# Part of the coefficient chain moved from POOL to DVE, the third W block turned ahead of the kernel sums, and a new order of the first Toeplitz loads

## The chip, the core and the metric

One core of one Trainium2 chip runs the kernel. The metric is device time in microseconds (us). Engines: PE is TensorE, DVE VectorE, ACT ScalarE, POOL GpSimd; SP issues the DMAs here.

## What is computed

x is (128, 32, 512): batch, channel h, position l. Two residual layers follow each other, in fp32:

```python
# layer 0: a diagonal state-space convolution along l, lengths per batch entry
dt = exp(log_dt); A = -exp(log_A_real) + 1j * A_imag; dtA = A * dt[:, None]
Cs = (C[..., 0] + 1j * C[..., 1]) * (exp(dtA) - 1.0) / A
K  = 2.0 * einsum('hn,hnl->hl', Cs, exp(dtA[:, :, None] * arange(L))).real
x  = x + mask * (causal_convolution(x * mask, K) + x * mask * D)
# layer 1: a gated MLP, 512 -> 1376 -> 512, each product with a rank-16 adapter chosen per batch entry
gate = x @ W_gate.T + 0.5 * B_gate[idx] @ (A_gate[idx] @ x);  up = likewise
x = x + (silu(gate) * up) @ W_down.T + 0.5 * B_down[idx] @ (A_down[idx] @ (silu(gate) * up))
```

The causal convolution is done as a product with a Toeplitz matrix of K.

## The kernel before

**Layout.** A tile is four channels by 128 batch entries, so there are eight tiles. All weights stay in SBUF after a preparation that runs once. Products keep fp32 accuracy by splitting each operand into a rounded high and a low part (ACT writes `_hi`, DVE the rest `_lo`) and adding three matmuls (`product`, L1458 to L1460). The 1376 features are split into eleven blocks fc = 0 to 10 (fc 0 is short, 96 wide). "W block" here means one fc: W_gate, W_up, W_down and A_down of its features, called its four kinds.

**Turning a W block.** SP loads the four kinds into `stage`, where two blocks have room, so a load of fc waits until PE has turned fc - 2 (`load_turn`). PE turns each kind by transposes into four PSUM banks (`turn`, L1432: 12 of 128x128 and one of 128x80, so 13), each kind waiting until the bank's previous content was moved. ACT moves the results into `wg_all` and `wd_all` (`move`, L797, L798); from block `solo` on, DVE moves the last two kinds (`move_late`, L1125, L1126).

**The preparation around the change.** (a) Coefficients: POOL works out Cs and 1/A in small steps on 32 partitions (`coefficients`, L186 to L742), each waiting for the step before it. ACT and DVE make the wave tables `trig` and `mags` beside it; DVE multiplies them in two wave products (L1097, L1100). PE turns the packed coefficients (L1440), DVE copies them (L1103), multiplies (L1106) and sums into `g_fac` (L1108). (b) Kernel sums: 16 fp32 matmul records on PE (L1450) give K in two PSUM banks; ACT and DVE copy them into `k_sb`, DVE adds D, SP stores the rows of K to DRAM (L609) and reads them back as Toeplitz tiles `toep` (L583). (c) After that a list of steps, `plan`, sets the order on PE, ACT and DVE alike; each engine walks the list and does its own part of each step.

The steps of `plan`: K copies the sums. W turns a W block. B n (n = 0 to 17) turns a piece of the adapters' B matrices (L1411), and DVE copies it out for even n, ACT for odd n. From n = 8 on all B use one bank (`td`), so B n waits for the copy of B n-1. O and P put a B matrix in order on ACT and DVE. V masks a channel of x on DVE (L1325), U turns it on PE and splits it (`uT_hi` on ACT, L845; `uT_lo` on DVE, L1154). A turns the adapters' A. T splits a Toeplitz tile (`th` on ACT, L852; `tl` on DVE, L1159). C is the Toeplitz product on PE, twelve matmuls; D masks its result and adds x on DVE (L1169, L1172). X turns the new x and splits it. S splits the first two blocks of `wg_all`. F and R wait. Then PE makes the low-rank product of the adapters (`lora_in`), DVE masks it (L1185), and the first tile's gates follow.

**What is loaded when.** SP issues in program order, and a wait in it holds all later issues: blocks 0 and 1, the adapters, `resid` (the first tile's x, 1 MB), a row of zeros for K's padding, blocks 2 and 3, then, once K is ready, the four stores of K, block 4, two Toeplitz tiles, block 5, two more Toeplitz tiles, the rest. `EARLY = 2` says that blocks 0 and 1 are turned ahead of the kernel sums.

Of the kernel before, what the change touches and what calls it, by code (L numbers as in the profile page):

```python
# [11 lines left out]
ALU = mybir.AluOpType  # L12
# [3 lines left out]
P = 128  # L16
B, H, L = 128, 32, 512
N = 64
# [27 lines left out]
EARLY = 2  # L46
# [10 lines left out]
SUMMED, ANGLES_E, PACKED_C = 3, 8, 22  # L57
# [18 lines left out]
class Shared:  # L76
# [78 lines left out]
    def gpsimd(self, pool):  # L155
# [32 lines left out]
        pool.tensor_tensor(prm[:, 11:13, :], re_im, re_im, ALU.mult).then_inc(sem("pool_step"), 1)  # L188
        pool.wait_ge(sem("pool_step"), 2)
        pool.tensor_tensor(prm[:, 13, :], prm[:, 11, :], prm[:, 12, :], ALU.add).then_inc(sem("pool_step"), 1)  # L190

    def scalar(self, act):
        sem = self.sem
        act.wait_ge(sem("rates_in"), 48)
        act.activation(self.dt_t[:, :], self.dt_raw[:, :], ACT.Exp).then_inc(sem("rates_exp"), 1)
        act.activation(self.prm[:, 2, :], self.prm[:, 0, :], ACT.Exp).then_inc(sem("rates_exp"), 1)

# [51 lines left out]
class Variant:  # L249
# [14 lines left out]
    def __init__(self, nc, ctx, sem, args, common, groups, ht, stacked):  # L264
# [123 lines left out]
        if stacked:  # L388
# [4 lines left out]
            def conv(j):  # L393
                return [("C", j), ("D", j)]

            self.plan = [("O", 0), ("P", 0), ("K",)] + blocks(0, 2) + [w[0], ("V", 0), ("V", 1)] + blocks(2, 2) + \
                [("O", 1), ("U", 0), ("U", 1)] + blocks(4, 2) + [("P", 1)] + blocks(6, 2) + \
                [("O", 2), ("A", 0), ("A", 1), w[1], ("P", 2), ("V", 2), ("F",), ("T", 0), ("T", 1)] + \
                conv(0) + blocks(8, 1) + [("U", 2), w[2], ("V", 3)] + blocks(9, 1) + [("T", 2)] + \
                conv(1) + blocks(10, 1) + [("X", 0), ("U", 3), w[3]] + blocks(11, 1) + [("T", 3)] + \  # L400
                conv(2) + blocks(12, 1) + [("X", 1), w[4]] + blocks(13, 1) + \
                conv(3) + blocks(14, 1) + [("X", 2), w[5]] + blocks(15, 1) + [("X", 3), w[6]] + blocks(16, 1) + \
                [w[7], ("S", 1), ("S", 0)] + blocks(17, 1) + [w[8], ("R",)]
        else:
            self.plan = [("K",)] + weights + [("G",), ("R",), ("V", 0)] + \
# [21 lines left out]
        self.PADDED = 3  # L427
        self.CLEARED = 4 if stacked else 0
        self.KERNEL_DMAS = 1 + SUMS
        self.KERNEL_MOVES = 1  # L430
        self.solo = 3 if stacked else FC
# [120 lines left out]
    def sync(self, sp):  # L552
# [57 lines left out]
        load_turn(EARLY + 2, P)  # L610
# [3 lines left out]
        for fc in range(EARLY + 3, FC):  # L614
# [49 lines left out]
    def gpsimd(self, pool):  # L664
# [8 lines left out]
        if self.stacked:  # L673
            pool.memset(self.wd_all[:, 1:FC, L + WROWS + 2 * RANK:], 0.0).then_inc(sem("cleared"), 1)
# [1068 lines left out]
```

## Time and profile before

| what | value |
|---|---|
| median of 3 runs | 1060.94 us (1058.77 to 1061.01) |
| profiled execution | 1060.67 us, span of its instructions 1058.9 us |
| PE busy | 1032.4 us, 97% |
| DVE, ACT, POOL busy | 517.4, 411.0, 71.8 us |
| DMA, share of 16 engines | 10.9% on the one data queue |
| granted TensorE clock, mean | 0.991 |

The profile is of one execution. Times are us from the first instruction. A timeline row is: start, duration, engine, line, operation, output and inputs, how many rows were merged, and in brackets how long the engine was idle before it and what ended that. Durations of PE's matmuls overlap, since they are pipelined. The granted clock is 1.00 at 2.4 GHz and 0.50 at 1.2 GHz. For a DMA the profile gives the time from issue to landing.

### The profile page before, as it was taken

What the parts mean: (1) busy time and instruction counts of PE and PEld (TensorE: products, weight loads), DVE (VectorE), ACT (ScalarE), POOL (GpSimd) and SP (SyncE); (2) the same over time, 40 slices, a digit from 0 to 9 for tenths busy, and PEclk for the clock granted to TensorE, in tenths of its full rate; (3) what the DMA queues carried; (4) which work ended last, traced back from release to release, by engine and by line L of the source; (5) the groups of instructions that cost most, each with busy time, mean ns of one, the idle gap of its engine ahead of it and who ended that gap; (6) DMA issues with size and microseconds to landing.
All of it is one profiled execution on the core that took longest, in us unless ns stands there. A gap on an engine that the chain in (4) does not pass through costs nothing.

```text
span 1058.9 us, 12983 instructions
## 1 busy us (share of the span) xinstructions
PE 1032.4 (97%) x4837; PEld 857.1 (81%) x4837; DVE 517.4 (49%) x707; ACT 411.0 (39%) x611; POOL 71.8 (7%) x94
## 2 busy tenths in 40 slices
PE   5799999999999999999999999999999999999997
PEld 4787888888888888888888888888888888888885
DVE  6674443744446353554436454463445644364333
ACT  4565332642335332453325432353334533253221
POOL 8210000010001000010000100010000100000000
PEclk8899999999999999999999999999999999999999
DMA  7450000111002010020000110020100200000001
GB/s 214 137 166 1 20 21 1 40 40 40 0 0 79 0 40 0 0 79 20 20 0 25 54 40 0 0 79 0 40 0 0 79 20 20 0 0 40 1 1 42
DMA packets 23360, 35.94 MB, mean 34 GB/s; under 512 B 4236, under 2 KB 11208, under 8 KB 22312
## 3 DMA queue, kind: packets, MB, share of 16 engines
q1 hardware_dynamic: 23336, 35.64, 10.9%
q8 instruction: 13, 0.21, 0.1%
q14 instruction: 11, 0.09, 0.0%
HBM read 27.16 MB, written 8.47 MB: 34 GB/s over the span
## 4 chain that ended last, share of the span: by engine, by line
PE 94%; DVE 2%; POOL 2%; ACT 1%; issue 1%; DMA 0%; POOLq 0%; DVEq 0%; ACTq 0%
PE ring L1460 18%; PE ring L1459 18%; PE ring L1458 18%; PE ring L1524 8%; PE down L1460 7%; PE down L1459 7%; PE down L1458 7%; PE td L1459 2%; PE td L1460 2%; PE td L1458 2%; PE ring L1488 1%; PE down L1579 1%; PE ring L1475 1%; PE down L1432 1%; DMA stage<-in_L_cond_W_down 0%
## 5 line engine op out<-in xcount | busy, mean ns | idle before, releaser
L1458 PE MATMUL ring<-xT_hi,wgs_hi 128*128 128x512 f32 x704 | 277.6, 394 | 0.7 <-DVE silu L1268 0.7
L1460 PE MATMUL ring<-xT_hi,wgs_lo 128*128 128x512 f32 x704 | 275.9, 392 | 0.0
L1459 PE MATMUL ring<-xT_lo,wgs_hi 128*128 128x512 f32 x704 | 274.9, 390 | 0.0
L1268 DVE TENSOR_TENSOR silu<-silu,ring 128x512 f32<-128x512 f32 (+1 forms) x88 | 60.4, 686 | 265.5 <-PE ring L1524 260.3
L1458 PEld LDWEIGHTS ring<-xT_hi,wgs_hi 128*128 128x128 f32 x704 | 132.4, 188 | 28.7 <-DVE silu L1268 1.1
L1460 PEld LDWEIGHTS ring<-xT_hi,wgs_lo 128*128 128x128 f32 x704 | 132.2, 188 | 28.3
L1459 PEld LDWEIGHTS ring<-xT_lo,wgs_hi 128*128 128x128 f32 x704 | 132.4, 188 | 27.6
L912 ACT CAST act_hi<-silu 128x512 fp32r<-128x512 f32 (+1 forms) x88 | 54.6, 621 | 257.4 <-DVE silu L1268 257.3
L1458 PE MATMUL down<-wds_hi,act_hi 128*128 128x512 f32 (+1 forms) x352 | 137.7, 391 | 0.0
L1460 PE MATMUL down<-wds_hi,act_lo 128*128 128x512 f32 (+1 forms) x352 | 137.2, 390 | 0.0
L1459 PE MATMUL down<-wds_lo,act_hi 128*128 128x512 f32 (+1 forms) x352 | 137.1, 390 | 0.0
L1140 DVE TENSOR_TENSOR wgs_lo<-wg_all,wgs_hi 128x1024 fp32r<-128x1024 f32 x88 | 107.6, 1224 | 25.5 <-ACT wgs_hi L828 25.2
L906 ACT ACTIVATE silu<-ring 128x512 f32<-128x512 f32 (+1 forms) x88 | 52.6, 598 | 144.7 <-PE ring L1524 142.3
L688 POOL TENSOR_TENSOR u_mask<-x_in,len_mask 128x512 f32<-128x512 f32 x28 | 43.3, 1556 | 802.6 <-DMA x_in<-in_x 802.6
L828 ACT CAST wgs_hi<-wg_all 128x1024 fp32r<-128x1024 f32 x88 | 92.2, 1049 | 0.0
L1291 DVE TENSOR_TENSOR act_lo<-silu,act_hi 128x512 fp32r<-128x512 f32 (+1 forms) x88 | 60.9, 692 | 55.0 <-ACT act_hi L912 55.0
L1145 DVE TENSOR_TENSOR wds_lo<-wd_all,wds_hi 128x640 fp32r<-128x640 f32 x88 | 75.9, 863 | 16.1 <-ACT wds_hi L834 16.1
L834 ACT CAST wds_hi<-wd_all 128x640 fp32r<-128x640 f32 x88 | 64.0, 727 | 37.6 <-PE down L1460 37.4
L1458 PEld LDWEIGHTS down<-wds_hi,act_hi 128*128 128x128 f32 (+1 forms) x352 | 66.2, 188 | 14.1
L1459 PEld LDWEIGHTS down<-wds_lo,act_hi 128*128 128x128 f32 (+1 forms) x352 | 66.1, 188 | 14.0
L1460 PEld LDWEIGHTS down<-wds_hi,act_lo 128*128 128x128 f32 (+1 forms) x352 | 66.1, 188 | 13.8
L1524 PE MATMUL ring<-low_lo,b 128*128 128x512 f32 (+1 forms) x176 | 69.8, 397 | 0.0
(199 smaller groups left out, 1153.3 us busy)
## 6 DMA issues: line engine op xcount, KB each, us to landing
toep<-kernel_rows SPq DMA_DIRECT2D x32, 256.0 KB, 3.6
x_in<-in_x SPq DMA_DIRECT2D x28, 256.0 KB, 3.5
out_x<-resid SPq DMA_DIRECT2D x7, 1024.0 KB, 4.6
stage<-in_L_cond_W_gate SPq DMA_DIRECT2D x10, 256.0 KB, 3.2
stage<-in_L_cond_W_up SPq DMA_DIRECT2D x10, 256.0 KB, 3.9
stage<-in_L_cond_W_down SPq DMA_DIRECT2D x10, 256.0 KB, 4.4
resid<-in_x SPq DMA_DIRECT2D x1, 1024.0 KB, 8.4
out_x<-resid SPq DMA_DIRECT2D x4, 256.0 KB, 2.9
```

Source lines behind the costliest of these rows:

```text
L828: act.copy(self.wgs_hi[:, fc % 2, :], self.wg_all[:, fc, :]).then_inc(sem("wg_hi"), 1)
L834: act.copy(self.wds_hi[:, fc % 2, :], self.wd_all[:, fc, :]).then_inc(sem("wd_hi"), 1)
L906: act.activation(self.silu[0:rows, :], self.bank(t, ("g", fc))[0:rows, 0:self.tok], ACT.Silu)\
L912: act.copy(self.act_hi[0:rows, fc % 2, :], self.silu[0:rows, :]).then_inc(sem("act_hi"), 1)
L1140: dve.tensor_tensor(self.wgs_lo[:, fc % 2, :], self.wg_all[:, fc, :], self.wgs_hi[:, fc % 2, :].bitcast(F32), ALU.subtract).then_inc(sem(" ...
L1145: dve.tensor_tensor(self.wds_lo[:, fc % 2, :], self.wd_all[:, fc, :], self.wds_hi[:, fc % 2, :].bitcast(F32), ALU.subtract).then_inc(sem(" ...
L1268: dve.tensor_tensor(silu, silu, self.bank(t, ("u", fc))[0:features(fc)[1], 0:tok], ALU.mult)\
L1291: dve.tensor_tensor(self.act_lo[0:rows, fc % 2, :], self.silu[0:rows, :], self.act_hi[0:rows, fc % 2, :].bitcast(F32), ALU.subtract).then_ ...
L1458: pe.matmul(out, lh, rh, start=start, stop=False)
L1459: pe.matmul(out, lh, rl, start=False, stop=False)
L1460: return pe.matmul(out, ll, rh, start=False, stop=stop)
L1524: last = pe.matmul(bank[0:n, :], self.b[m][o][:, first:first + n], low[:, 0, :], start=False, stop=o == 1, skip_group_check=fc == 0)
```

## The change

Five edits, all in the preparation:

- ACT scales -exp(log_A_real) by one half and A_imag by one half, so POOL's negation (L186) and its doubling of 1/A (L727) are gone. POOL stops after the numerators; the last six steps (two of 32x128, four of 32x64) run on DVE between the two wave products.
- `EARLY` is 3: block 2 is turned ahead of the kernel sums (PE before the sums, ACT in the new step M), its loads stand ahead of `resid` in SP, and `solo` is 4, so block 3, now the first W of the plan, is moved by ACT alone.
- Block 3 is turned right after the sums; the wait for the copies of the sums stands at B 0 instead of K.
- Two whole-tile memsets on POOL (`wg_all`, `wd_all`, block 0) become a later small one, and ACT no longer waits for them.
- SP reads the Toeplitz tiles right after the stores of K. In the plan P 2 comes after T 1, and B 12 and B 13 stand side by side.

```diff
-EARLY = 2
+EARLY = 3
...
     def gpsimd(self, pool):
...
-        re_im = prm[:, 3:0:-2, :]
-        pool.wait_ge(sem("rates_exp"), 2)
-        pool.tensor_scalar(prm[:, 3, :], prm[:, 2, :], -1.0, None, ALU.mult).then_inc(sem("pool_step"), 1)
+        re_im = prm[:, 3::22, :]
+        pool.wait_ge(sem("halves"), 2)
...
     def scalar(self, act):
...
+        act.mul(self.prm[:, 3, :], self.prm[:, 2, :], -0.5).then_inc(sem("halves"), 1)
+        act.mul(self.prm[:, 25, :], self.prm[:, 1, :], 0.5).then_inc(sem("halves"), 1)
...
-            self.plan = [("O", 0), ("P", 0), ("K",)] + blocks(0, 2) + [w[0], ("V", 0), ("V", 1)] + blocks(2, 2) + \
-                [("O", 1), ("U", 0), ("U", 1)] + blocks(4, 2) + [("P", 1)] + blocks(6, 2) + \
-                [("O", 2), ("A", 0), ("A", 1), w[1], ("P", 2), ("V", 2), ("F",), ("T", 0), ("T", 1)] + \
+            self.plan = [("O", 0), ("M",), ("P", 0), ("K",), w[0]] + blocks(0, 2) + [("V", 0), ("V", 1)] + \
+                blocks(2, 2) + [("O", 1), ("U", 0), ("U", 1)] + blocks(4, 2) + [("P", 1)] + blocks(6, 2) + \
+                [("O", 2), ("A", 0), ("A", 1), w[1], ("V", 2), ("F",), ("T", 0), ("T", 1), ("P", 2)] + \
                 conv(0) + blocks(8, 1) + [("U", 2), w[2], ("V", 3)] + blocks(9, 1) + [("T", 2)] + \
                 conv(1) + blocks(10, 1) + [("X", 0), ("U", 3), w[3]] + blocks(11, 1) + [("T", 3)] + \
-                conv(2) + blocks(12, 1) + [("X", 1), w[4]] + blocks(13, 1) + \
-                conv(3) + blocks(14, 1) + [("X", 2), w[5]] + blocks(15, 1) + [("X", 3), w[6]] + blocks(16, 1) + \
-                [w[7], ("S", 1), ("S", 0)] + blocks(17, 1) + [w[8], ("R",)]
+                conv(2) + blocks(12, 2) + [("X", 1), w[4]] + blocks(14, 1) + \
+                conv(3) + blocks(15, 1) + [("X", 2), w[5]] + blocks(16, 1) + [("X", 3), w[6]] + blocks(17, 1) + \
+                [("S", 1), ("S", 0), w[7], ("R",)]
...
-        self.solo = 3 if stacked else FC
+        self.solo = 4 if stacked else FC
...
     def sync(self, sp):
...
-        sp.dma_start(self.resid[:, :, :], self.x[:, 0:ht, :]).then_inc(sem("x_first"), 16)
         sp.wait_ge(sem("zeroed"), 1)
         sp.dma_start(self.kernel_dram.ap()[:, 0:PAD], self.zeros[:, :]).then_inc(sem("stored"), 16)
-        for fc in range(2, EARLY + 2):
+        load_turn(2, P)
+        sp.dma_start(self.resid[:, :, :], self.x[:, 0:ht, :]).then_inc(sem("x_first"), 16)
+        for fc in range(3, EARLY + 2):
             load_turn(fc, P)
...
-        load_turn(EARLY + 2, P)
         sp.wait_ge(sem("stored"), 16 * self.KERNEL_DMAS)
         for j in range(self.nx):
             load_toep(0, j, j)
-        for fc in range(EARLY + 3, FC):
+        for fc in range(EARLY + 2, FC):
             load_turn(fc, P)
...
     def coefficients(self, pool):
...
-        pool.memset(self.wg_all[:, 0, :], 0.0).then_inc(sem("padded"), 1)
-        pool.memset(self.wd_all[:, 0, :], 0.0).then_inc(sem("padded"), 1)
+        if not self.stacked:
+            pool.memset(self.wg_all[:, 0, :], 0.0).then_inc(sem("padded"), 1)
+            pool.memset(self.wd_all[:, 0, :], 0.0).then_inc(sem("padded"), 1)
...
-        step(pool.tensor_tensor(pair(by_a), pair(n), pair(scaled), ALU.mult))
...
-        step(pool.tensor_scalar(to_re, re, -1.0, None, ALU.mult))
-        assert done[0] == PACKED_C
+        assert done[0] == NUMERATORS
...
     def vector(self, dve):
...
         step(dve.tensor_tensor(trig[:, 0:2, :], trig[:, 0:2, :],
                                mags[:, 0, :].unsqueeze(1).to_broadcast([P, 2, L]), ALU.mult))
...
+        dve.wait_ge(sem("pool_step"), NUMERATORS)
+        step(dve.tensor_tensor(pair(by_a), pair(n), pair(scaled), ALU.mult))
+        step(dve.tensor_tensor(pair(by_a_turned), prm[:, n + 1:n - 1:-1, :], pair(scaled), ALU.mult))
+        step(dve.tensor_tensor(re, prm[:, by_a, :], prm[:, by_a + 1, :], ALU.add))
+        step(dve.tensor_tensor(im, prm[:, by_a_turned, :], prm[:, by_a_turned + 1, :], ALU.subtract))
+        step(dve.tensor_tensor(to_im, prm[:, by_a_turned, :], prm[:, by_a_turned + 1, :], ALU.subtract))
+        step(dve.tensor_scalar(to_re, re, -1.0, None, ALU.mult))
+        assert done[0] == PACKED_C
         dve.wait_ge(sem("act_step"), SINES_B)
         step(dve.tensor_tensor(trig[:, 2:4, :], trig[:, 2:4, :], mags[:, 1:3, :], ALU.mult))
...
     def tensor(self, pe):
...
-        pe.wait_ge(sem("pool_step"), PACKED_C)
+        pe.wait_ge(sem("dve_step"), PACKED_C)
...
-            elif step[0] == "K":
+            elif step[0] == "K" and not self.stacked or step == ("B", 0):
                 pe.wait_ge(sem("down_free"), self.KERNEL_MOVES)
                 pe.wait_ge(sem("sums_moved1"), 1)
+                if step[0] == "B":
+                    self.tensor_stacked(pe, *step)
```

How the order on the engines moves (line numbers are those of each kernel; L1432, L1440, L1450, L1411, L1475, L1488 of before are L1452, L1460, L1470, L1431, L1495, L1508 in the changed one).

PE around the kernel sums, before. `pack` is the packed coefficients, `trig`, `g_fac` the kernel sums, `stage` a W block, `order` a B block, `x_mid` the masked x:

```order
L1440 MATMUL td<-ident,pack 128x32 x2
L1450 MATMUL td<-trig_59,g_fac_58 128x128 x4
L1450 MATMUL ring<-trig_59,g_fac_58 128x128 x4
L1411 MATMUL td<-ident,order_1 128x86 x4
L1411 MATMUL ring<-ident,order_1 128x86 x4
L1432 MATMUL down<-ident,stage 128x128 x12
L1432 MATMUL down<-ident,stage 128x80
L1411 MATMUL ring<-ident,order_1 128x86 x8
L1475 MATMUL ring<-ident,x_mid 128x128 x8
```

and now:

```order
L1460 MATMUL td<-ident,pack 128x32 x2
L1452 MATMUL down<-ident,stage 128x128 x12
L1452 MATMUL down<-ident,stage 128x80
L1470 MATMUL td<-trig_59,g_fac_58 128x128 x4
L1470 MATMUL ring<-trig_59,g_fac_58 128x128 x4
L1452 MATMUL down<-ident,stage 128x128 x12
L1452 MATMUL down<-ident,stage 128x80
L1431 MATMUL td<-ident,order_1 128x86 x4
L1431 MATMUL ring<-ident,order_1 128x86 x12
L1495 MATMUL ring<-ident,x_mid 128x128 x8
```

Block 2 stands ahead of the sums, block 3 directly behind them, and B 0 to B 3 follow without a W block between.

SP from the adapters' A to the second of the loads that follow, before:

```order
L597 DMA stage_a<-in_L_cond_A_up 80x512
L599 DMA resid<-in_x 128x2048
L601 DMA kernel_rows<-zeros 32x128
L140 DMA stage<-in_L_cond_W_gate 128x512
L140 DMA stage<-in_L_cond_W_up 128x512
L140 DMA stage<-in_L_cond_W_down 128x4x128
```

and now:

```order
L599 DMA stage_a<-in_L_cond_A_up 80x512
L602 DMA kernel_rows<-zeros 32x128
L141 DMA stage<-in_L_cond_W_gate 128x512
L141 DMA stage<-in_L_cond_W_up 128x512
L141 DMA stage<-in_L_cond_W_down 128x4x128
L141 ISA
L141 DMA stage<-in_L_cond_A_down 80x128
L604 DMA resid<-in_x 128x2048
```

The 1 MB of `resid` moved from ahead of block 2's four loads to behind them (the ISA row is SP's wait for a free place in `stage`).

PE from B 12 behind the third Toeplitz product to the first matmul of the fourth, before:

```order
L1411 MATMUL td<-ident,order_1 128x86 x4
L1488 MATMUL ring<-ident,x_mid 128x128 x4
L1432 MATMUL down<-ident,stage 128x128 x12
L1432 MATMUL down<-ident,stage 128x80
L1411 MATMUL td<-ident,order_1 128x86 x4
L1458 MATMUL ring<-th_64,uT_hi_62 128x512
```

and now:

```order
L1431 MATMUL td<-ident,order_1 128x86 x8
L1508 MATMUL ring<-ident,x_mid 128x128 x4
L1452 MATMUL down<-ident,stage 128x128 x12
L1452 MATMUL down<-ident,stage 128x80
L1431 MATMUL td<-ident,order_1 128x86 x4
L1478 MATMUL ring<-th_64,uT_hi_62 128x512
```

Eight transposes stand together, B 12 and B 13, and B 14 stands where B 13 stood.

## Rows read from the trace of the kernel before

**Rows 1.** Stretches: length, busy PE, PEld, DVE, ACT, POOL; PEclk; DMA share; GB/s.
```profile
23.30:25.20 1.90, 1.85 (x8) 1.85 (x9) 1.80 (x6) 0.00 (x0) 1.18 (x2) 0.50 0.98 302
...
29.30:31.90 2.60, 2.60 (x15) 2.60 (x14) 1.36 (x3) 1.93 (x3) 1.78 (x2) 0.50 0.37 47
31.90:34.00 2.10, 1.57 (x16) 1.40 (x16) 0.73 (x1) 2.05 (x5) 0.00 (x0) 0.95 0.79 240
...
42.30:44.00 1.70, 1.69 (x4) 1.41 (x5) 0.46 (x1) 0.00 (x0) 0.00 (x0) 0.51 0.24 79
```
**Rows 2.** Timeline of DVE and of PE around the kernel sums.
```profile
21.02 0.22 DVE L1103 COPY packT<-td 128x64 f32<-128x64 f32 x1 [3.80 <-PE td L1440]
...
23.35 2.08 PE L1450 MATMUL td<-trig,g_fac 128*128 128x128 f32 x8 [2.44 <-DVE g_fac L1108]
25.22 1.92 PE L1450 MATMUL ring<-trig,g_fac 128*128 128x128 f32 x8
...
29.12 2.90 PE L1432 MATMUL down<-ident,stage 128*128 128x128 f32 x13
```
**Rows 3.** Timeline of POOL (first and last moved step) and of DVE's second wave product.
```profile
17.86 0.45 POOL L736 TENSOR_TENSOR prm<-prm 32x128 f32<-32x128 f32 x1
...
20.08 0.36 POOL L742 TENSOR_SCALAR pack<-pack 32x64 f32<-32x64 f32 x1
...
15.85 1.37 DVE L1100 TENSOR_TENSOR trig<-trig,mags 128x1024 f32<-128x1024 f32 x1
```
**Rows 4.** Timeline of SP's issues, then the DMA view: KB, us from issue to landing.
```profile
12.64 0.37 SPq L597 DMA_DIRECT2D stage_a<-in_L_cond_A_up  x1
13.06 0.42 SPq L599 DMA_DIRECT2D resid<-in_x  x1
...
14.00 0.42 SPq L140 DMA_DIRECT2D stage<-in_L_cond_W_gate  x1
...
15.96 0.42 SPq L140 DMA_DIRECT2D stage<-in_L_cond_W_gate  x1
...
stage_a<-in_L_cond_A_up SPq DMA_DIRECT2D x1, 160.0 KB, 6.4
...
resid<-in_x SPq DMA_DIRECT2D x1, 1024.0 KB, 8.4
...
stage<-in_L_cond_W_gate SPq DMA_DIRECT2D x1, 256.0 KB, 8.2
...
stage<-in_L_cond_W_gate SPq DMA_DIRECT2D x1, 256.0 KB, 8.8
```
**Rows 5.** Timeline of ACT between the sums and the first copy of u.
```profile
30.22 0.59 ACT L798 COPY wg_all<-down 128x512 f32<-128x512 f32 x1
...
34.45 1.07 ACT L845 CAST uT_hi<-ring 128x512 fp32r<-128x512 f32 x2
```
**Rows 6.** Timeline of DVE and PE around the first Toeplitz product.
```profile
40.53 0.42 DVE L1060 TENSOR_TENSOR order<-stage_bd,order 128x256 fp32r<-128x256 f32 x1
...
42.31 0.74 PE L1458 MATMUL ring<-th,uT_hi 128*128 128x512 f32 x1 [3.03 <-DVE tl L1159]
...
46.01 0.69 DVE L1169 TENSOR_TENSOR x_mid<-ring,len_mask 128x512 f32<-128x512 f32 x1 [3.24 <-PE ring L1460]
```
**Rows 7.** Timeline: B 12, its copy, B 13; last, from the chain, the W turn.
```profile
55.24 0.49 PE L1411 MATMUL td<-ident,order 86*128 86x86 f32 x4
...
56.78 0.74 DVE L1053 CAST b<-td 128x344 fp32r<-128x344 f32 x1
...
57.66 0.49 PE L1411 MATMUL td<-ident,order 86*128 86x86 f32 x4
...
56.16 1.38 PE down L1432 x13
```
**Rows 8.** The chain that ended last, in order of time: the last load, the low-rank mask.
```profile
64.60 4.65 DMA stage<-in_L_cond_W_down
...
73.00 0.68 DVE low_f L1185
```

More of the change, by code:

```diff
@@ L56 @@
 MAGS, SINE_E, SINES_A, SINES_B = 4, 5, 7, 8
-SUMMED, ANGLES_E, PACKED_C = 3, 8, 22
+SUMMED, ANGLES_E, SCALED, NUMERATORS = 2, 7, 8, 14
+PACKED_C = 16
 def features(fc):
@@ L673, in gpsimd @@
         if self.stacked:
-            pool.memset(self.wd_all[:, 1:FC, L + WROWS + 2 * RANK:], 0.0).then_inc(sem("cleared"), 1)
+            tail = L + WROWS + 2 * RANK
+            pool.memset(self.wd_all[:, :, tail:], 0.0).then_inc(sem("cleared"), 1)
+            pool.wait_ge(sem("cleared"), 1)
+            pool.memset(self.wd_all[SHORT:P, 0, 0:tail], 0.0).then_inc(sem("cleared"), 1)
+            pool.wait_ge(sem("cleared"), 2)
             for m in range(3):
@@ L735, in coefficients, with coefficient_slots @@
         step(pool.tensor_tensor(prm[:, n + 1, :], prm[:, by_c_turned, :], prm[:, by_c_turned + 1, :], ALU.subtract))
-        step(pool.tensor_tensor(pair(by_a), pair(n), pair(scaled), ALU.mult))
-        step(pool.tensor_tensor(pair(by_a_turned), turned_pair(n), pair(scaled), ALU.mult))
-        re, im, to_im, to_re = (pack[:, k // 2, k % 2 * N:(k % 2 + 1) * N] for k in (4, 5, 6, 7))
-        step(pool.tensor_tensor(re, prm[:, by_a, :], prm[:, by_a + 1, :], ALU.add))
-        step(pool.tensor_tensor(im, prm[:, by_a_turned, :], prm[:, by_a_turned + 1, :], ALU.subtract))
-        step(pool.tensor_tensor(to_im, prm[:, by_a_turned, :], prm[:, by_a_turned + 1, :], ALU.subtract))
-        step(pool.tensor_scalar(to_re, re, -1.0, None, ALU.mult))
-        assert done[0] == PACKED_C
+        assert done[0] == NUMERATORS
+    def coefficient_slots(self):
+        return 11, 14, 16, 18, 20, 22, 4
     def masks(self, pool):
@@ L813, in scalar @@
         if self.stacked:
-            act.wait_ge(sem("padded"), self.PADDED)
             move(0, SHORT, (0, 1))
@@ L818, in scalar @@
             .then_inc(sem("act_step"), 1)
-        act.wait_ge(sem("padded"), self.PADDED)
+        if not self.stacked:
+            act.wait_ge(sem("padded"), self.PADDED)
         move(0, SHORT, (2, 3) if self.stacked else None)
-        for fc in range(1, EARLY):
-            move(fc, P)
+        move(1, P)
         def split_gate(t, fc):
@@ L939, in scalar @@
                 move(step[1], P)
+            elif step[0] == "M":
+                for fc in range(2, EARLY):
+                    move(fc, P)
             elif step[0] == "K":
@@ L1098, in vector, with pair @@
                                mags[:, 0, :].unsqueeze(1).to_broadcast([P, 2, L]), ALU.mult))
+        def pair(k):
+            return prm[:, k:k + 2, :]
+        n, by_a, by_a_turned, scaled = self.coefficient_slots()[3:]
+        re, im, to_im, to_re = (pack[:, k // 2, k % 2 * N:(k % 2 + 1) * N] for k in (4, 5, 6, 7))
+        dve.wait_ge(sem("pool_step"), NUMERATORS)
[6 more added lines that the diff above has]
+        assert done[0] == PACKED_C
         dve.wait_ge(sem("act_step"), SINES_B)
```

16 lines of the change are left out of this document (8 added, 8 removed).

## The prediction

> **What bounds the kernel now.** I read first the busy shares of the page's first part, then the table of stretches for the clock [rows 1]. TensorE (PE) is busy for 97% of the span, nearly all of it in the tiles, of which nothing is edited. Everything the change touches lies in the preparation before about 73 us, so the question is only by how much the first tile starts earlier. I read the preparation from its milestones: the kernel sums on PE start at 23.35 us because VectorE (DVE) ends g_fac then, and end at 27.14 us, 3.79 us at the 1.2 GHz level [rows 1, 2]. ScalarE (ACT) starts the first copy of a turned u at 34.45 us [rows 5]. The first Toeplitz product starts at 42.31 us, when DVE ends tl [rows 6]. DVE masks the low-rank product at 73.00 us, and from there the chain to the first tile's gates is the same in both kernels [rows 8]. The forecast is the shift of that last milestone. Of two engines that wait for each other only the later one counts, so each part is judged at the milestone that it feeds.
>
> **The change part by part.**
>
> *Six coefficient steps from POOL to DVE.* POOL runs them from 17.86 to 20.44 us, 2.58 us, and PE turns the result only then [rows 3]. On DVE they stand between the two wave products, so the second product, now from 15.85 us, starts after them [rows 3]. Their price on DVE is not shown; a copy of 64 elements a lane took it 0.22 us [rows 2], so I take 1.7 us for six of 64 or 128 with their semaphores, an estimate from that row, between 1.3 (0.22 each) and 2.6 us (as on POOL). If the numerators are there by 15.8 us, DVE ends the six at 17.5, the product (1.37) at 18.9, and the packed copy, the powers and g_fac, which now run from 21.02 to about 23.3, at 21.25 us [rows 2]. Are they there? POOL loses two memsets, a negation and a doubling, so they move up from 17.78 us to about 14.6; if nothing moved up, g_fac would be ready at 23.2. So g_fac moves by 2.1 us, at the least by 0.1.
>
> *Third W block (fc 2) turned before the sums.* PE now has 13 transposes between the packed coefficients and the sums. They took 2.90 us at the 1.2 GHz level [rows 2]. They need the block's loads. Now resid's 1 MB is queued ahead of them: A_up of the adapters lands at 12.64 + 6.4 = 19.0 us, resid at 13.06 + 8.4 = 21.5, the block's W_gate at 14.00 + 8.2 = 22.2 [rows 4]. Put ahead of resid, W_gate should land the 2.46 us between A_up and resid earlier, at 19.7 us, its two followers at the pace of PE. Transposes from 19.7 end at 22.6 us. That is after g_fac, so **the sums start at 22.6, not 23.35: -0.75**, and it is the loads that set it; the coefficient steps have 1.35 us to spare, which also covers the 2.6 us end of their price. Resid, landing some 2.5 us later at about 24, is not read before V0 near 28 us.
>
> *The clock in the sums.* PE now works without a hole from 19.7 us. The row that shows a rise has PE in transposes alone from 29.3 to 31.9 at 0.50, after some two microseconds with holes, and 0.95 right after [rows 1]. So I expect the rise inside the sums; the ends are none (3.79 us) and all at 2.4 GHz (1.9 us); nearest to that row is a rise late in them: 3.1 us, **-0.7**. Sums end at about 25.7 instead of 27.14.
>
> *From the sums to u's copy on ACT.* Now 27.14 to 34.45, 7.3 us. From 30.22 on ACT moves the W block's parts, copies a B block and makes the ordering cast, 4.2 us with 0.5 of waits for PE, which turns the block only there [rows 5]; before 30.22 lie two bank copies and the wait for B and for the first turned part. In the changed order PE goes from the sums straight into the fourth block (fc 3), whose loads (unmoved in the queue, the first landing at 15.96 + 8.8 = 24.8 us) are there or just landing [rows 4], while ACT and DVE copy the sums. ACT's own work is then 4.2 - 0.5 and the two bank copies at 0.59 each [rows 5], 4.9 us; with hand-overs 5.0, so **-2.3**; ends 4.6 and 7.3. The third block's moves lie on ACT's idle time before 25 us.
>
> *Toeplitz loads.* SP issues them right after the four stores of the kernel rows instead of behind four loads. Rows ready at 26.7, stores issued until 28.8, landed by about 31, Toeplitz rows 3.8 us later at 35; ACT reaches them at about 36. Costed at nothing: ACT's work in front hides it, with 1 us to spare; without that cover it would cost what it is late. The fifth block's loads now stand before the stores in SP, but wait only for transposes that end at 22.6. The sixth block's loads move behind the Toeplitz loads and are needed only some 6 us after the first product.
>
> *Order P2 behind the Toeplitz splits on DVE.* DVE works without a hole up to tl, and P2's two steps (the longer 0.42, both together 0.55 us) stand ahead of it [rows 6]. They go into the 3.2 us in which DVE waits for the first product: **-0.55**. The first product then starts near 38.0 us, 4.3 earlier. PE idles 2.5 us before it, instead of 3.0, so I leave it at the clock it had (0.51, 3.7 us from 42.31 to 46.01) [rows 1, 6].
>
> *Two B blocks in a row after the third product (12 and 13).* They share one bank, and block 13 waits until DVE has copied block 12. Now X1 and a W block stand between, and block 13 still starts at 57.66, right behind the copy's end at 57.52 [rows 7]. So from block 12 (55.24) to block 13 remains 2.42 us, but X1 (56.16 less 55.24 and block 12's 0.49, so 0.43) and the W block (1.38) no longer lie in it and come after it, and block 14 with some 0.3 comes ahead of the fourth product: **+2.15**. The ends are 0 (if the copy came early) and 2.4.
>
> *From the fourth product to the low-rank mask.* Now 15.1 us, from block 13's end near 57.9 to 73.00 [rows 7, 8]. A W block's transposes (1.38 us), a B block and X3 are gone from the part of it that ends with the turn of block fc 8. Laid out: the product 2.1, B15 and X2 0.75, fc 8's turn 1.4, so 4.3; only then can the last load be issued, 4.65 us to land; and from its landing at 69.25 to the mask now pass 3.75 [rows 8]. X3, fc 9 and two B blocks fit into the 4.65, as now. That makes 12.7 us, **-2.4**; ends -1.4 (the W block alone) and -3.0.
>
> Sum: -0.75 - 0.7 - 2.3 - 0.55 + 2.15 - 2.4 = -4.55 us. The profiled execution took 1060.67 us (span 1058.9 and 1.8 around it), 0.27 under the median of 1060.94, so 1056.4 us against that median. A measurement of this kernel can tell about 0.2%, 2.1 us, from no change.
>
> **The rivals.**
>
> *Sums all at 1.2 GHz.* If the transposes do nothing for the clock, the sums take 3.79 us: 1057.1. For it: the rows show 0.50 all through the sums now, and a rise cannot be timed from one row; against it, the rise at 31.9 came after transposes alone [rows 1]. The Trainium skill (TensorE: Matmul & The Clock Gate, Part 4: PE-mode transpose) says that a transpose does not count as busy for the clock the way a matmul does. By that rule this rival would hold; the trace disagrees, with 0.50 to 0.95 after only transposes.
>
> *Better.* PE's clock stays up before the first product, since the idle time is 0.5 us shorter; that product then takes half of 3.7, 1.85 less: 1054.5. Or blocks 12 and 13 cost nothing: 1054.2. Against both: 2.5 us is near the 3.0 that let it fall, and block 13's start right behind the copy.
>
> *Loads no earlier.* If the order in the queue does not set the landing, W_gate lands at 22.2, the transposes end at 25.0, and the sums start 2.4 us later than I forecast: 1058.8. For it: these landings are long (8.2 us) and hardly differ between neighbours; against: resid's 1 MB lies ahead of it in the queue and the landings are in the order of issue [rows 4].
>
> *The clock falls at the held pair.* PE idles some 1.7 us between blocks 12 and 13; falling to 1.2 GHz, X1, a W block and the product would take about 2.7 us more: 1059.1. Against: the only falls in these rows came after longer idle times.
>
> *Slower.* One mechanism, PE's new place behind the third block's loads: if its first load lands no sooner than the fourth block's now (24.8 us), the transposes end at 27.7, the sums start 5.1 us later than I forecast and run 3.79: +5.8, so 1062.2. It decides from a start of the sums at about 26.5 us on, each microsecond costing one; over 0.2% slower it is from 28.6 on. Against: no load in these rows took as long as the 11.3 us that this needs from an issue near 13.5 [rows 4].
>
> **How the numbers follow.** Forecast 0.52; sums at 1.2 GHz 0.12; better 0.13; loads no earlier 0.09; clock falls at the pair 0.08; slower 0.06. The range goes from 1053.9 (better, with the other terms at their good ends) to 1059.1 (the pair), leaving out under 2 in 10. Faster by over 0.2% (under 1058.8): the first three and half of the fourth, 0.82. Slower by over 0.2%: half of the last, 0.03. Within 0.2%: the rest, 0.15.
>
> **What would show it.** Right: sums starting near 22.6 us, released by transposes of the third block and not by g_fac; the six DVE steps under 2 us; ACT without waits between the sums and u's copy; first product near 38; a hole of some 1.7 us on PE between blocks 12 and 13; the mask near 68.5. Wrong: g_fac releasing the sums, the first product released by a Toeplitz load, no hole at the pair, or a tile that takes another time than now.

## The result, and the profile after

The changed kernel took 1057.53 us, the median of 18 runs (1054.71 to 1060.12), against 1060.28 us for the kernel before (18 runs, 1058.10 to 1061.27): ratio 0.9976, 95% interval [0.9968, 0.9985], so about 2.5 us faster. The profiled execution took 1057.58 us (span 1055.7), 3.09 less than that of before.

From the low-rank mask to the end the two kernels are alike: from its start to that of the first silu 9.38 us in both (73.00 to 82.38, and 69.82 to 79.20). Everything happened ahead of the mask, in the stretches that the prediction took. Its terms, and what the profiled execution shows:

| stretch | forecast us | this execution us | from the rows |
|---|---|---|---|
| start of the sums | -0.75 | -1.57 | 21.78 less 23.35 |
| length of the sums | -0.7 | -1.56 | 2.23 less 3.79 |
| sums to the first copy of u | -2.3 | -0.59 | 6.72 less 7.31 |
| that copy to the first product (P2) | -0.55 | -0.48 | 7.38 less 7.86 |
| first product to B block 12 | 0 | -0.25 | 12.68 less 12.93 |
| B block 12 to the fourth product | +2.15 | +3.66 | 6.36 less 2.70 |
| fourth product to the mask | -2.4 | -2.39 | 12.67 less 15.06 |
| sum | -4.55 | -3.18 | 69.82 less 73.00 |

So this execution falls 1.37 us short of the forecast. The two early gains beyond it (0.82 and 0.86) are used up by the way to u's copy (1.71 less than forecast), and the pair of B blocks costs 1.51 more.

The timeline of PE around the sums (start and length in us, engine, line, what it computes; in brackets the idle time before and what ended it) answers to [rows 2, 4]:

```profile
19.03 2.96 PE L1452 MATMUL down<-ident,stage 128*128 128x128 f32 x13 [1.17 <-DMA stage<-in_L_cond_W_gate]
21.78 1.34 PE L1470 MATMUL td<-trig,g_fac 128*128 128x128 f32 x8
22.95 1.06 PE L1470 MATMUL ring<-trig,g_fac 128*128 128x128 f32 x8
24.72 0.66 PE L1452 MATMUL down<-ident,stage 128*128 128x128 f32 x4 [0.71 <-DMA stage<-in_L_cond_W_gate]
25.55 0.65 PE L1452 MATMUL down<-ident,stage 128*128 128x128 f32 x4 [0.17 <-DMA stage<-in_L_cond_W_up]
26.39 0.73 PE L1452 MATMUL down<-ident,stage 128*128 128x128 f32 x5 [0.18 <-DMA stage<-in_L_cond_W_down]
```

The third block's W_gate, issued at 13.53, released its transposes at 19.03, 5.5 us later (8.2 before). They run without a hole into the sums: the loads set the start, as forecast, and 0.67 us sooner than the 19.7 forecast. The next three rows are the miss. PE is done with the sums at 24.01, and then each part of the fourth block waits for its load. The timelines of DVE and POOL show the moved steps, which answer to [rows 3]:

```profile
14.46 1.26 POOL L742 TENSOR_TENSOR prm<-prm 32x64 f32<-32x64 f32 x1
...
15.82 0.28 DVE L1112 TENSOR_TENSOR prm<-prm 32x128 f32<-32x128 f32 x1 [0.28 <-POOL prm L742]
...
17.19 0.30 DVE L1117 TENSOR_SCALAR pack<-pack 32x64 f32<-32x64 f32 x1
17.53 1.22 DVE L1120 TENSOR_TENSOR trig<-trig,mags 128x1024 f32<-128x1024 f32 x1
```

The numerators are there at 15.72, the six steps take 1.67 us (1.7 forecast), and g_fac ends at 21.08, ahead of the transposes' end. Now the pair of B blocks on PE, which answers to [rows 7]:

```profile
50.79 0.48 PE L1431 MATMUL td<-ident,order 86*128 86x86 f32 x4
53.20 0.80 PE L1431 MATMUL td<-ident,order 86*128 86x86 f32 x4 [1.93 <-DVE b L1059]
53.80 1.06 PE L1508 MATMUL ring<-ident,x_mid 128*128 128x128 f32 x4
54.65 2.41 PE L1452 MATMUL down<-ident,stage 128*128 128x128 f32 x13
```

Block 13 starts 2.41 us behind block 12, as forecast (2.42), but what follows runs at the low level: the W block takes 2.41 us where 1.38 to 1.55 is its time at the high one. The table of stretches (length, busy PE, PEld, DVE, ACT, POOL, then the granted clock, DMA share, GB/s) tells where, and answers to [rows 1]:

```profile
19.10:21.70 2.60, 2.60 (x13) 2.43 (x14) 2.53 (x4) 1.17 (x2) 2.58 (x2) 0.50 1.09 392
21.80:24.00 2.20, 2.20 (x18) 2.02 (x16) 2.13 (x5) 0.80 (x3) 1.42 (x3) 0.89 1.02 361
38.10:39.40 1.30, 1.29 (x6) 1.17 (x7) 0.94 (x3) 0.00 (x0) 0.00 (x0) 0.98 0.94 272
39.40:40.80 1.40, 1.40 (x9) 1.40 (x9) 0.00 (x0) 0.00 (x0) 0.00 (x0) 0.50 0.76 176
53.20:56.40 3.20, 3.20 (x17) 3.20 (x18) 0.69 (x1) 1.92 (x3) 0.00 (x0) 0.50 0.00 0
```

The clock rises early in the sums, stays up, falls inside the first product (39.4), is back up at 43, and falls again after the pair's hole (53.0).

### The profile page after: what moved, and what is told of

Same layout as the page of the kernel before. It is cut to its first block, busy times and chain, and to the rows that moved or that the text cites. A ratio compares the mean times of both kernels' runs of the same rounds, so it can differ in the third digit from the quotient of the medians.

```text
span 1055.7 us, 12981 instructions
## 1 busy us (share of the span) xinstructions
PE 1031.7 (98%) x4837; PEld 856.0 (81%) x4837; DVE 517.8 (49%) x710; ACT 412.6 (39%) x616; POOL 67.0 (6%) x85
## 4 chain that ended last, share of the span: by engine, by line
PE 91%; DVE 1%; ACT 1%; issue 0%; DVEq 0%; ACTq 0%
PE ring L1480 17%; PE ring L1479 17%; PE ring L1478 17%; PE ring L1544 8%; PE down L1480 7%; PE down L1479 7%; PE down L1478 7%; PE td L1479 2%; PE td L1480 2%; PE td L1478 2%; PE down L1599 1%; PE ring L1495 1%; PE ring L1508 1%; DVE low_f L1205 0%; DVE resid L1294 0%
```

## The experiments

All milestones in one table, from the timelines of the profiled executions (us). "u" is ACT's first copy of u; "W" the length of the W block's turn ahead of the first product; "fall" where the granted clock first drops after the sums, to the nearest half microsecond.

| kernel | sums end | u | W | first product | its length | 3rd to 4th product | 4th to mask | fall |
|---|---|---|---|---|---|---|---|---|
| before | 27.14 | 34.45 | 1.55 | 42.31 | 3.66 | 4.65 | 15.06 | 42.5 |
| changed | 24.01 | 30.73 | 1.54 | 38.11 | 2.71 | 8.30 | 12.67 | 39.5 |
| e1 | 25.88 | 31.04 | 2.90 | 39.92 | 3.76 | 4.66 | 13.78 | 32.5 |
| e2 | 25.11 | 30.66 | 1.55 | 38.37 | 2.10 | 6.76 | 12.65 | 30.5 |
| e3 | 27.03 | 32.03 | 2.90 | 40.90 | 2.12 | 6.76 | 12.59 | 32.5 |
| e4 | 24.35 | 30.67 | 1.55 | 38.30 | 2.12 | 6.76 | 12.83 | 30.0 |
| e5 | 25.51 | 31.12 | 2.90 | 40.00 | 3.75 | 4.65 | 12.39 | 32.0 |
| e6 | 24.72 | 29.71 | 2.90 | 38.60 | 3.75 | 6.75 | 12.66 | 30.5 |
| e7 | 24.61 | 29.60 | 2.90 | 38.49 | 3.75 | 4.65 | 12.44 | 30.5 |
| e8 | 24.88 | 29.87 | 2.90 | 38.87 | 2.12 | 4.66 | 13.34 | 31.0 |
| e9 | 24.68 | 30.00 | 2.90 | 39.37 | 3.74 | 6.76 | 12.64 | 30.5 |
| e10 | 24.94 | 30.36 | 2.90 | 39.25 | 3.75 | 6.76 | 12.66 | 31.0 |
| e11 | 24.88 | 30.32 | 1.55 | 37.70 | 3.61 | 6.76 | 12.63 | 38.0 |
| e12 | 23.80 | 28.80 | 1.55 | 36.19 | 2.11 | 4.65 | 12.39 | none |

**e1_pair_apart**: the tail of the order of before, kept with the rest of the change.

```diff
-  conv(2) + blocks(12, 2) + [("X", 1), w[4]] + blocks(14, 1) + \
-  conv(3) + blocks(15, 1) + [("X", 2), w[5]] + blocks(16, 1) + [("X", 3), w[6]] + blocks(17, 1) + \
-  [("S", 1), ("S", 0), w[7], ("R",)]
+  conv(2) + blocks(12, 1) + [("X", 1), w[4]] + blocks(13, 1) + \
+  conv(3) + blocks(14, 1) + [("X", 2), w[5]] + blocks(15, 1) + [("X", 3), w[6]] + blocks(16, 1) + \
+  [("S", 1), ("S", 0)] + blocks(17, 1) + [w[7], ("R",)]
```

> The changed kernel with the tail of the B blocks as it was: block 13 stands again behind X1 and the W block, 14 behind the fourth product, and so on to 17. My theory (the held pair costs PE a hole of 1.9 us in which the granted clock falls, so X1 and the W block behind it run at 1.2 GHz): the distance from the start of block 12 to the start of the fourth product falls from 6.36 us to about 2.7 us, and the time is 2.2 to 3.7 us under the changed kernel, some 1054 us. Rival (the hole only moves: DVE, which is nearly as busy as PE there, or the last load holds PE later by as much): distance 2.7 us, but the mask of the low-rank product no earlier than 69 us and the time within 1 us of the changed kernel.

Measured: 1056.12 us (5 runs), ratio 0.9957 [0.9944, 0.9969]; the change's own is 0.9976 [0.9968, 0.9985], so the medians put the held pair's loss at 1.4 us, with intervals that just touch. From the third to the fourth product pass 4.66 us, as before. But a hole of the same kind opens further on, between blocks 16 and 17, where block 17 waits for a copy that stands on DVE behind a split and a W move (PE's timeline):

```profile
63.08 0.60 PE L1431 MATMUL td<-ident,order 128*128 128x128 f32 x4
65.35 0.63 PE L1431 MATMUL td<-ident,order 128*128 128x128 f32 x4 [1.67 <-DVE bd L1059]
```

**e2_steps_on_pool**: the six coefficient steps back on POOL, PE waiting for POOL's count.

```diff
-  dve.wait_ge(sem("pool_step"), NUMERATORS)
-  step(dve.tensor_tensor(pair(by_a), pair(n), pair(scaled), ALU.mult))
...
+  step(pool.tensor_tensor(pair(by_a), pair(n), pair(scaled), ALU.mult))
...
-  pe.wait_ge(sem("dve_step"), PACKED_C)
+  pe.wait_ge(sem("pool_step"), PACKED_C)
```

> The changed kernel with the six coefficient steps back on POOL behind the numerators; the second wave product then follows the first at once. My theory (the sums are set by the third block's loads, and what brings the numerators forward is the work taken off POOL, not the move to DVE): six steps on POOL from 15.7 us end at 18.3 to 19.5 us, g_fac is ready at 21 to 22.3 us, the sums start 0 to 0.6 us later than at 21.78, and the time is within 0.5 us of the changed kernel, since the fourth block's loads at 24.7 to 26.4 us set what follows. Rival (the move itself is a main source of the gain): the sums start over 1.5 us later and the time rises by as much.

Measured: 1058.14 us (10 runs), ratio 0.9988 [0.9973, 1.0002]; its interval overlaps the change's, so on time this is inconclusive. The profile says why little can be seen: PE got the coefficients at 19.61 (17.55 in the changed kernel), the sums started 0.92 us later, a little past the 0 to 0.6 expected, and ended 1.1 us later, and u's copy came at the same moment (30.66 and 30.73). What the six steps gain at the sums is lost again at the fourth block's loads.

**e3_resid_first**: resid's load ahead of the third block's again.

```diff
-  load_turn(2, P)
   sp.dma_start(self.resid[:, :, :], self.x[:, 0:ht, :]).then_inc(sem("x_first"), 16)
+  load_turn(2, P)
```

> The changed kernel with resid's 1 MB again ahead of the third block's loads. Expected of the order in the queue: W_gate of the third block lands at about 21.8 us instead of 19.0, its transposes end near 24.7, the sums start about 2.8 us later than at 21.78 us and end near 27 us. My theory (the sums' early end is lost again to the fourth block's loads, whose last part lands near 26.4 us in both): the first copy of u on ACT moves by only 0.5 to 1.2 us from 30.73, the time by 0.5 to 1.2 us. Rival (each microsecond at the sums is one at the end): 2.3 to 2.8 us slower than the changed kernel.

Measured: 1060.96 us (12 runs), ratio 1.0005 [0.9994, 1.0017]. The queue's order does set the landing: W_gate releases PE at 21.51 instead of 19.03, and the sums end 3.0 us later. But the expected size was too small: this one line takes back the whole gain, 3.4 us on the medians, more even than the rival's 2.3 to 2.8. The profile accounts for 1.3 us at u's copy; the rest of the shift of the first product (2.79) is 1.49 us behind it, and there stands a fall of the clock (PE, then DVE):

```profile
31.33 1.09 PE L1495 MATMUL ring<-ident,x_mid 128*128 128x128 f32 x8 [1.73 <-DVE b L1059]
...
35.82 2.90 PE L1452 MATMUL down<-ident,stage 128*128 128x128 f32 x13
40.90 0.47 PE L1478 MATMUL ring<-th,uT_hi 128*128 128x512 f32 x1 [2.18 <-DVE tl L1179]
...
38.62 0.69 DVE L1146 COPY wd_all<-down 128x512 f32<-128x512 f32 x1 [1.39 <-PE down L1452]
```

PE waits 1.73 us ahead of u's turn; soon after its work resumes, at 32.5, the clock is down, the W block takes 2.90 us, and DVE, which must move its last part before it can split the Toeplitz rows, waits 1.39 us. This execution cannot stand for the median, though: it took 1057.94 us, the second fastest of the twelve, and its low-rank mask comes at 69.69, no later than the changed kernel's 69.82, since its first product ran at the high level (2.12 us) and no fall came at the pair. That the line costs the gain is measured; how the 3.4 us come about is not shown.

**e4_filler_pair**: 16 unused transposes in the hole of the held pair.

```diff
+  if n == 13:
+      ...
+      for k in range(FILL):    # FILL = 16
+          pe.transpose(self.job_bank[3][:, 2 * P:3 * P], ident[:, :], ident[:, :])
```

> The changed kernel with 16 added transposes of the identity between blocks 12 and 13, into a part of a PSUM bank that nothing reads, with one wait for a copy that is long over; some 1.8 us of added PE work in the hole of 1.9 us. My theory (the clock falls because PE stands still in the hole): PE keeps 2.4 GHz through X1, the W block and the fourth product; the distance from block 12 to the fourth product falls from 6.36 us to about 4.9 us, and the time falls by 0.5 to 1.5 us although work was added. Rival (the low clock there has another cause, or transposes do not hold it): distance 6.4 us or more, time the same or up to 0.5 us longer.

Measured: 1057.45 us (11 runs), ratio 0.9970 [0.9959, 0.9982], no different from the change. In the profile no clock falls at the pair, but neither does it in e2, e3, e6, e9, e10 and e11, which have the empty hole: there too 6.75 or 6.76 us pass from the third to the fourth product. So the fall at the pair, 1.54 us in the profiled execution of the change, does not come in most profiled executions, and filling that hole brings nothing that the medians show.

**e5_last_block_last**: e1, with the last W block ahead of block 17.

```diff
-  [("S", 1), ("S", 0)] + blocks(17, 1) + [w[7], ("R",)]
+  [("S", 1), ("S", 0), w[7]] + blocks(17, 1) + [("R",)]
```

> Blocks 12 and 13 apart as in e1_pair_apart, and block 17 behind the last W block instead of right behind block 16, where e1 made a new hole of 1.67 us. My theory (the held pair is what the changed kernel loses, and e1 gained less than it could only because its 16 and 17 made the same hole again): no hole over 0.6 us on PE between the first Toeplitz product and the low-rank product other than for loads; the fourth product to the mask takes about 12.7 to 13.0 us instead of 13.8 in e1; time 2.0 to 3.0 us under the changed kernel, some 1055 us, about 0.5% under the kernel before. Rival (the loads of the last W block then hold PE as long): 13.5 us or more from the fourth product to the mask, time as e1.

Measured: 1054.90 us (6 runs), ratio 0.9948 [0.9935, 0.9962], below the change's interval. The W block now fills the hole that e1 had, and from the fourth product to the mask pass 12.39 us instead of 13.78 in e1; from the third product to the fourth pass 4.65 us, as in e1 and in the kernel before.

**e6_resid_behind_fc3**: resid behind the fourth block's loads too.

```diff
-  load_turn(2, P)
+  for fc in range(2, 4):
+      load_turn(fc, P)
   sp.dma_start(self.resid[:, :, :], self.x[:, 0:ht, :]).then_inc(sem("x_first"), 16)
-  for fc in range(3, EARLY + 2):
+  for fc in range(4, EARLY + 2):
```

> The changed kernel with resid's 1 MB behind the fourth block's loads too. My theory (after the sums it is the fourth block's loads that hold PE, ACT and DVE, not ACT's own work): those loads land some 2.5 us earlier, its transposes follow the sums at once, the first copy of u on ACT starts near 29.4 us instead of 30.73, the time is 1.0 to 1.5 us under the changed kernel. Rival (resid, now landing near 27 us, holds the masked u and takes the place of that wait): first copy of u at 30.3 us or later, time within 0.4 us of the changed kernel.

Measured: 1056.37 us (12 runs), ratio 0.9967 [0.9955, 0.9978]; the medians give 1.2 us, with intervals that overlap. The step itself is plain in the profile: the fourth block's transposes follow the sums without a wait, and u's copy comes 4.99 us behind the sums instead of 6.72.

```profile
23.66 1.06 PE L1471 MATMUL ring<-trig,g_fac 128*128 128x128 f32 x8
24.55 1.54 PE L1453 MATMUL down<-ident,stage 128*128 128x128 f32 x13
```

**e7_both** is e5 and e6 together; **e8_both_filler_first** is e7 with 16 unused transposes on PE ahead of the first product, in the hole in which it waits for tl.

```diff
   elif step[0] == "F":
       ...
+      for k in range(FILL):    # FILL = 16
+          pe.transpose(self.ring[RING - 1][:, 0:P], ident[:, :], ident[:, :])
```

> e5 and e6 together. If both theories hold and the parts lie behind each other on the path, the gains add: 3 to 4.5 us under the changed kernel, 1053 to 1054.5 us, about 0.6% under the kernel before. Rival (the last W block's loads or DVE take the place of what was removed): no better than the better one of e5 and e6.

> e7 with 16 added transposes of the identity into the first product's PSUM bank in the idle time of PE ahead of the first Toeplitz product, which start when that bank's last reader is done. Theory (in many executions the clock falls in or right after that idle time, and the spread between executions is that): PE's idle time there shrinks from 2.5 to under 1 us, the mean over the executions is 0.3 to 1 us under e7, and the slowest executions come nearer to the fastest. Rival (the clock there does not depend on that idle time): same mean and same spread as e7.

Measured: e7 1055.15 us (6 runs), 0.9948 [0.9935, 0.9962], the same as e5: the gains did not add as the theory had it, and e6's does not show on top in the medians. In the profiled executions it does: the mask comes at 67.38 in e7 and at 68.72 in e5. e8 1052.55 us (5 runs), 0.9932 [0.9919, 0.9945], 2.6 us under e7 on the medians, where 0.3 to 1 was expected, with intervals that overlap. First the table of stretches of e8, then the timeline of its PE:

```profile
33.70:36.30 2.60, 2.60 (x15) 2.60 (x14) 1.39 (x4) 2.18 (x8) 0.58 (x2) 0.50 0.73 213
36.40:38.20 1.80, 1.80 (x12) 1.80 (x11) 1.71 (x5) 0.85 (x2) 0.00 (x0) 0.54 0.90 295
38.30:38.90 0.60, 0.60 (x9) 0.60 (x7) 0.60 (x2) 0.00 (x0) 0.00 (x0) 1.00 0.79 221
```

```profile
36.38 2.73 PE L1665 MATMUL ring<-ident 128*128 128x128 f32 x16
38.87 0.48 PE L1480 MATMUL ring<-th,uT_hi 128*128 128x512 f32 x1
```

With the hole full of transposes the clock is back up before the product, which takes 2.12 us and not 3.75 as in e7. One profile does not make the filler the only way there: in e2, e3 and e4 the clock was back in time without one (2.10 to 2.12 us). The transposes themselves run 0.4 us past the point where e7 starts its product (38.49), because they began at the low level.

**e9_p2_back**: P2 back ahead of the Toeplitz splits on DVE.

```diff
-  w[1], ("V", 2), ("F",), ("T", 0), ("T", 1), ("P", 2)]
+  w[1], ("P", 2), ("V", 2), ("F",), ("T", 0), ("T", 1)]
```

**e10_toeplitz_behind_load**: the sixth block's loads ahead of the Toeplitz loads.

```diff
+  load_turn(EARLY + 2, P)
   sp.wait_ge(sem("stored"), 16 * self.KERNEL_DMAS)
...
-  for fc in range(EARLY + 2, FC):
+  for fc in range(EARLY + 3, FC):
```

> The changed kernel with P2's two ordering steps back ahead of V2 and of the Toeplitz splits on DVE. Theory (the term of -0.55 is real): tl ends 0.5 to 0.7 us later relative to th's cast, the first product starts at 38.6 to 38.8 us instead of 38.11, the held pair and what follows move by the same, and the median is 0.4 to 0.7 us above the changed kernel's 1057.5. Rival (something other than DVE's own work sets the first product): the product starts within 0.2 us of 38.11 and the time is the same. A shift of the whole by more than 1.5 us would have to come with another place at which the granted clock falls.

> The changed kernel with the sixth block's loads issued ahead of the wait for the stored kernel rows, so ahead of the Toeplitz loads, as the fifth block's stood before the change. Theory (the Toeplitz loads are hidden): the Toeplitz loads still go out at 29.5 to 30.2 us, land 1 to 2 us later than 33.84 because 0.8 MB is queued ahead of them, and ACT still reaches th near 36.0 without a wait for a load; first product within 0.3 us of 38.11, median within 0.4 us of 1057.5. Rival (the earlier place is worth something): they land behind 36.5, th's cast waits for the load, and the first product is 0.5 to 2.5 us later, with the median up by as much.

Measured: e9 1058.56 us (10 runs), 0.9981 [0.9970, 0.9993]; e10 1057.84 us (6 runs), 0.9971 [0.9959, 0.9984]. Neither can be told from the change on time, and both profiles have the fall at 30.5 or 31.0 that the changed kernel's lacks, so they are to be read against each other. From u's copy to the first product pass 8.89 us in e10, exactly as in e6 and e7, whose Toeplitz loads are early: the place of these loads is worth nothing, though they went out at 30.30 and not at 29.54. In e9 pass 9.37, 0.48 more; that is P2 (0.55 in the sum).

**e11_filler_u0**: the change with 13 unused transposes behind B block 3, in the hole ahead of u's turn; **e12_two_fillers**: e8 with the same.

```diff
+  if self.stacked and step == ("U", 0):
+      ...
+      for k in range(FILL_U):    # FILL_U = 13
+          pe.transpose(self.job_bank[3][:, 2 * P:3 * P], ident[:, :], ident[:, :])
```

> The changed kernel with 13 unused 128x128 transposes on PE behind B block 3, in the 1.73 us in which PE waits there for DVE's copy before it turns the first u. Theory (what the sum left out is a clock fall at 30 to 32.5 us, after this hole, which the earlier rise of the clock made possible): with the hole filled the fall does not come there, the W block ahead of the first product is turned in 1.54 and not 2.90 us, DVE does not wait 1.4 us for it, and the first product starts at 37.9 to 38.3 us; a fall inside that product or at the held pair can still come. The median is 0.7 to 1.5 us below the changed kernel's, so 1056.0 to 1056.8, against a before of 1060.3. Rival (the fall at 30 to 32.5 belongs to the few profiled executions and not to most): the median stays within 0.4 us of 1057.5. Rival (the transposes only cost): u's copy comes 0.3 us or more later and the median rises.

> The version with resid behind the fourth block, the pair apart, the last W block before B block 17 and 16 unused transposes before the first product, with 13 more behind B block 3. Theory: neither of the two long holes of the preparation now lets the clock fall, the W block ahead of the first product takes 1.54 us, the 16 transposes about 1.9 us inside the hole, and the first product starts at 37.0 to 37.6 us instead of 38.87: 1.2 to 1.9 us better than the version without, a median of 1050.7 to 1051.4. Rival (the clock falls all the same, elsewhere, or the transposes themselves hold PE up): within 0.4 us of 1052.6 or above.

Measured: e11 1056.49 us (10 runs), 0.9968 [0.9958, 0.9978], inside what the theory gave (1056.0 to 1056.8), though its interval still overlaps the change's. e12 1051.87 us (4 runs), 0.9928 [0.9911, 0.9945], the fastest version here; that is 0.7 us under e8 where at least 1.2 was expected, and the intervals overlap. In both profiles the fall at 30 to 32.5 is gone; e11 has one at 38.0, in its first product, and e12, with both holes filled, has none. PE in e12:

```profile
26.20 1.59 PE L1678 MATMUL down<-ident 128*128 128x128 f32 x13
28.11 1.09 PE L1498 MATMUL ring<-ident,x_mid 128*128 128x128 f32 x8 [0.31 <-DVE b L1062]
...
32.09 1.55 PE L1455 MATMUL down<-ident,stage 128*128 128x128 f32 x13
34.05 1.97 PE L1666 MATMUL ring<-ident 128*128 128x128 f32 x16 [0.42 <-DVE a_lo L1057]
36.19 0.47 PE L1481 MATMUL ring<-th,uT_hi 128*128 128x512 f32 x1 [0.17 <-DVE tl L1182]
```

## Why the prediction was nearly right, and where it was not

The direction, the place and most milestones held; the gain is about 2 us smaller than the 4.55 of the sum, and some of the agreement is luck.

- *Start of the sums*: right in its mechanism. The loads set it, the order in the queue sets the loads (e3), and the six DVE steps cost 1.67 us against 1.7. It was mis-sized by 0.8 because W_gate landed 0.67 us sooner than forecast.
- *The clock in the sums*: the rise came inside them, as forecast, and in this execution earlier (2.23 us against 3.1). Over the profiles with the third block ahead, the sums take 2.0 to 3.6 us. The rival of sums all at the low level does not hold: in e8 PE does nothing but transposes from 32.59 to 38.87, and the granted clock goes from 0.50 to 1.00 in it. The Trainium skill (TensorE: Matmul & The Clock Gate, Part 4: PE-mode transpose) says that a transpose does not count as busy for the clock the way a matmul does; the trace of e8 disagrees.
- *From the sums to u's copy*: **this term failed in the profiled execution**. It said that the fourth block's loads "are there or just landing". That was true for sums that end at 25.7; these ended at 24.01, the loads land from 24.7 on, and -2.3 became -0.59. ACT, which was to run without waits here, waits for PE ahead of each of the three big moves (0.79, 0.24 and 0.25 us). That u's copy itself came at 30.73, where the forecast's own terms put it (25.7 and 5.0), is luck: two misses of 1.7 us cancel. The gain at the sums beyond the forecast was lost here, and e6, whose loads come earlier, shows the 5.0 to the hundredth (4.99).
- *Toeplitz loads, P2*: right. The loads are hidden (e10), P2 is worth 0.48 in e9.
- *The first product*: **here the prediction left out a step, and by the neighbours' profiles most executions lose by it**. It kept the clock up to the first product as it was. But the change does two things ahead of it. The clock rises at 22 to 25.6 us instead of 32. And the hole on PE ahead of u's turn grows from 0.53 to 1.73 us: in the kernel before, a W block's transposes stood between the B blocks while DVE copied and masked; the new order puts that W block ahead of all four, and PE waits for DVE instead (PE, before and changed):

```profile
33.24 1.09 PE L1475 MATMUL ring<-ident,x_mid 128*128 128x128 f32 x8 [0.53 <-DVE b L1053]
```

```profile
30.04 1.09 PE L1495 MATMUL ring<-ident,x_mid 128*128 128x128 f32 x8 [1.73 <-DVE b L1059]
```

In all ten versions e1 to e10 the clock falls again at 30 to 32.5, behind that hole. Where it is still low at the W block's turn (eight of the ten, 2.90 us), u's copy to the first product takes at least 8.87 us, against 7.38 where no fall comes: a loss of 1.5 us. The profiled execution of the change is one without that fall, so its rows alone would not have shown it; its first product even ran partly at the high level (2.71 us, where the forecast kept 3.7), and what it lacks it lost at the pair. e11, which fills the hole, has no such fall, and its median is 1.0 us lower. Intervals overlap there, so on time this part is argued, not shown. No run put the W block back between the B blocks.
- *The held pair*: right in its mechanism; +2.15 is +2.11 (6.76 less 4.65) in the six profiles that have the pair with its empty hole and no fall there. In the profiled execution the rival of a clock fall took place on top of it, +1.54 (8.30 less 6.76). The prediction gave that rival 0.08 because the only falls in the rows of before came after longer holes; here one came after 1.93 us, and those of e1 to e10 came after holes of 1.72 to 1.81.
- *Fourth product to the mask*: the number is right, 12.67 us against 12.7, but not by the path of the forecast, so this agreement is luck. The forecast had the last load land 4.65 us after its issue and set the rest. In this execution the last two W blocks' loads land 2.7 to 3.7 us after issue and hold PE for 0.3 us, PE ends the low-rank product near 68.7, and the mask waits for DVE, behind its two splits of `wg_all` (66.33 to 68.69) and its last W move, as the chain of waits of the changed kernel shows:

```profile
69.29 0.10 DVE wd_all L1145
69.39 0.15 DVE wd_all L1146
...
69.82 0.68 DVE low_f L1205
```

What the parts of the change are worth, as far as the runs tell: the third block's loads ahead of resid carry it (e3); the six steps and the Toeplitz loads are worth nothing that can be measured in this arrangement (e2, e10; the steps were not tried with the loads of e6). ACT's scaling, the memsets and `solo` were not run apart. The tail's gain (-2.4) is nearly all paid for by the pair (+2.15), and e5 shows that it need not be.

## What to carry to other kernels

An earlier milestone is a gain only as far as the next thing that it waits for: before a step is moved up, look up when the following stage's loads land, and move those with it (e6). A clock that rises earlier can fall earlier, so every hole on PE between the new rise and the end of the stage has to be priced again, and a new order can open holes of its own. Unused transposes in a hole are a cheap way to look whether the clock is the cause (e8, e11, e12); the medians then need enough runs to show it. Before two blocks that share a bank are put in a row, find independent work to stand between them; which work it is decides whether the hole goes or only moves (e1, e5).

## What was not expected of the hardware

The same kernel spreads by half a per cent, and the spread follows the mean granted clock of the execution: of the 18 runs of the changed kernel the fastest (1054.71 and 1055.34 us) had 0.997, the slowest three (1059.13 to 1060.12) 0.989 and 0.990. A single profile therefore shows one of several courses of the preparation. The granted clock has a gap at the start: in e2, e4 and e6 to e11 it reads 1.00 from the first microsecond through the sums, though in e8 the third block's 13 transposes take 2.96 us there, against 1.54 for those of the fourth block right behind the sums. The rise is read from the pace of PE's rows in these, and their mean clock leaves the early low stretch out. A hole that is followed by a fall costs the work behind it, not the hole: in the changed kernel the product that started at 38.11 ran 1.3 us at 0.98 before it fell to 0.50.

POOL's numerator step of 32x64 took 1.26 us (14.46 to 15.72) while DVE ran its first wave product (14.32, 1.22 us), against 0.31 us for the one of the same shape just ahead of it. The kernel before shows the same: 1.18 us for such a step at 16.21, beside its second wave product. In e2, which leaves the next step on POOL, that one too took 1.40 us beside the second wave product, and 0.44 us for the same shape after it. Work on POOL is dear beside such a product. With the six steps on POOL the coefficients are ready at 19.55 (e2), on DVE at 17.49, though the fourth block's loads left no use for that.
